# First keys and the first two groups' queries turned on TensorE into place, the rest of the setup inside the attention

### What does this kernel compute?

```python
proj = quant4(x) @ ternary_weight(Wqkv_w).T + Wqkv_b
q = proj.reshape(B, N, h, dk).transpose(0, 2, 1, 3)
k = proj.reshape(B, h, N, dk)
v = proj.reshape(B, h, N, dk)
q, k = (rotary(q, N), rotary(k, N))
ql, kl = (q @ U, k @ U)
att = jnp.einsum('bhnr,bhmr->bhnm', ql, kl) / math.sqrt(dk)
y = jax.nn.softmax(att, axis=-1) @ v
y = y.transpose(0, 2, 1, 3).reshape(B, N, d)
attn = quant4(y) @ ternary_weight(Wo_w).T
x = _layernorm(x + attn)
x = _layernorm(x + _L0_ffn_ref(x, ...))   # five ternary linear layers, 256 to 1024 and back
```

### Which lines change?

The first half of group 0's keys is rotated, its high part copied into two places of a tile `rot3` and the low part into a third, and TensorE turns the whole (KD) into the layout of key slot 0, from where it is copied into `KSL`; a store of these rows to DRAM stays, issued later. The first four heads' queries are rotated on VectorE ahead of the keys (QH), and both Q0 steps put their result straight into `QSL`. GpSimd's rotation of all queries, QT_, QG, QS, the second half of group 0's keys and the quantising, projection and rotation of the later groups have new places in the attention; the constant rows of `KSL` come by DMA from one filled row in place of eight fills. ScalarE takes over the scaling of the first projections. Cut to its core:

```diff
-BEFORE = [(XT, 0, OWN), (PR, 0, OWN), (PR, 1, OWN), (XT, 0, 0), (PR, 0, 0), (PR, 1, 0), (KT_, 0, 0), (QT_, 0, OWN),
-          (Q0, 0, OWN), (KT_, 1, 0), (QT_, 1, OWN), (XT, 0, 1), (QG, 0, OWN), (QS, 0, OWN)]
-WARMED = {(PR, 0, 0): 3, (KT_, 0, 0): 14}
-SETUP_AT = {0: (PR, 0, 1), 1: (PR, 1, 1), 5: (KT_, 0, 1), 6: (KT_, 1, 1), 8: (QG, 1, OWN), 9: (QS, 1, OWN),
-            10: (XT, 0, 2), 11: (PR, 0, 2), 12: (PR, 1, 2)}
-for _g in range(2, G):
+BEFORE = [(XT, 0, OWN), (PR, 0, OWN), (PR, 1, OWN), (XT, 0, 0), (PR, 0, 0), (PR, 1, 0), (QH, 0, OWN), (Q0, 0, OWN),
+          (XT, 0, 1), (KD, 0, 0), (KD, 1, 0)]
+BANKS_BEFORE = (7, 0, 1, 2, 3, 4, 5, 7, 5, 6, 4)
+SETUP_AT = {0: (KD, 2, 0), 1: (KT_, 1, 0), 2: (KD, 3, 0), 3: (PR, 0, 1), 4: (PR, 1, 1), 6: (KT_, 0, 1), 9: (KT_, 1, 1),
+            10: (Q0, 1, OWN), 13: (XT, 0, 2), 14: (PR, 0, 2), 15: (PR, 1, 2), 18: (KT_, 0, 2), 19: (QT_, 0, OWN),
+            20: (QG, 0, OWN), 21: (QS, 0, OWN), 23: (FO, 0, 0), 24: (KT_, 1, 2), 27: (XT, 0, 3), 28: (PR, 0, 3),
+            29: (PR, 1, 3), 33: (KT_, 0, 3), 36: (KT_, 1, 3), 38: (FO, 0, 1), 39: (QT_, 1, OWN), 40: (QG, 1, OWN),
+            41: (QS, 1, OWN), 42: (XT, 0, 4), 43: (PR, 0, 4), 44: (PR, 1, 4), 49: (KT_, 0, 4), 51: (KT_, 1, 4)}
+ROTATE_AT = {4: [(1, 0)], 6: [(1, 1)], 16: [(2, 0)], 21: [(2, 1)], 30: [(3, 0)], 33: [(3, 1)], 45: [(4, 0)], 49: [(4, 1)]}
+QUANTISE_AT = {10: 2, 24: 3, 36: 4, 51: 5}
...
+        def rotate_queries(pool, s, i):
+            h = slice(i * H // 2, (i + 1) * H // 2)
+            mine = qown[:, :, h, :]
+            for row, op in ((alpha[:, 0, :], ALU.mult), (bias[:, :], ALU.add)):
+                s.did(pool.tensor_tensor(mine, mine, row.rearrange("p (h f) -> p h f", f=DK)[:, h, :].unsqueeze(1).to_broadcast(
+                    [P, TQ, H // 2, DK]), op))
                 s.settle()
-                t = products_of(TPQ, i)
-                rotary_products(pool, s, t, qown[:, :, h, :], cos, sin)
-                rotary_sums(pool, t, qrot[:, :, h, :], qrot_ready)
-                pool.wait_ge(qrot_ready, 2 * i + 2)
+            cos, sin = (rotq[:, k, :, :].unsqueeze(2).to_broadcast([P, TQ, H // 2, HALF]) for k in range(2))
+            t = products_of(TPQ, 0)
+            rotary_products(pool, s, t, mine, cos, sin)
+            rotary_sums(pool, t, qrot[:, :, h, :], qrot_ready)
+            pool.wait_ge(qrot_ready, 2 * i + 2)
+        def rotate_few_queries(v, s):
+            for src, row, op in ((qown[:, :, 0:FEW, :], alpha[:, 0, :], ALU.mult), (qfew, bias[:, :], ALU.add)):
+                s.did(v.tensor_tensor(qfew, src, row.rearrange("p (h f) -> p h f", f=DK)[:, 0:FEW, :].unsqueeze(1).to_broadcast(
+                    [P, TQ, FEW, DK]), op))
+                s.settle()
+            cos, sin = (rotq[:, k, :, :].unsqueeze(2).to_broadcast([P, TQ, FEW, HALF]) for k in range(2))
+            rotary_products(v, s, few_products, qfew, cos, sin)
+            rotary_sums(v, few_products, qfew_rot, few_ready)
...
+            if g == 0:
+                s.did(v.tensor_tensor(projected[:, :, c, :], projected[:, :, c, :], multiplied, ALU.mult))
+                s.settle()
             v.tensor_tensor(V17[:, g * TQ:(g + 1) * TQ, c, 0:DK], projected[:, :, c, :], added, ALU.add).then_inc(proj_saved, 1)
             v.wait_ge(proj_saved, 2 * g + i + 1)
             if g:
                 v.wait_ge(rot_ready, 4 * g)
+            if (g, i) == (0, 1):
+                v.wait_ge(setup_full, USE[QH, 0, OWN] + 1)
             t = products_of(TP, i)
             rotary_products(v, s, t, V17[:, g * TQ:(g + 1) * TQ, c, 0:DK], rotk[:, 0, :, c, :], rotk[:, 1, :, c, :])
...
+            elif what == KD:
+                if i == 0:
+                    pe.wait_ge(rot_set, 1)
+                    pe.wait_ge(hi_saved, 2)
+                    pe.wait_ge(lo_ready, 1)
+                for k in range(4):
+                    for e in range(GH):
+                        ins = pe.matmul(bank[64 * e:64 * e + 64, k * P:(k + 1) * P],
+                                        rot3[:, 2 * e + k % 2, 2 * i + k // 2, :].bitcast(F32), ident[:, :], start=True, stop=True,
+                                        tile_position=(0, 64 * e))
+            elif what == QH:
+                pe.wait_ge(few_ready, 2)
+                for k in range(TQ):
+                    ins = pe.matmul(bank[0:FEW * DK, k * P:(k + 1) * P], qfew_rot[:, k, :, :].rearrange("p h f -> p (h f)"),
+                                    ident[:, :], start=True, stop=True)
...
+            elif what == PR:
+                to = qown[:, :, :, :].rearrange("p t h f -> p t (h f)") if g == OWN else xq[:, TURN[g] % 2, :, :]
+                for t in range(2):
+                    ins = act.activation(to[:, 2 * i + t, :], bank[:, t * D:(t + 1) * D], ACT.Copy,
+                                         scale=maxima_of(g)[:, 2, 2 * i + t:2 * i + t + 1])
+                ins.then_inc(scaled, 1)
+            elif what == QH:
+                r = slice(0, FEW * DK)
+                act.copy(qT[r, 0, :], bank[r, :]).then_inc(qT_copied, 1)
+                act.activation(qabs[r, 0, :], bank[r, :], ACT.Abs).then_inc(qT_copied, 1)
             elif what == Q0:
                 act.copy(QSL[:, 0, :], bank).then_inc(q_high, 1)
+            elif what == KD:
+                act.copy(KSL[:, 0, i * QW:(i + 1) * QW], bank).then_inc(k_direct, 1)
...
+        def store_direct_keys(eng):
+            eng.wait_ge(setup_read, USE[KD, 3, 0] + 1)
+            for e in range(GH):
+                eng.dma_start(KSD[0, 0, :, 0:2 * DK, e * 256:(e + 1) * 256].rearrange("c f k -> f c k"),
+                              KSL[64 * e:64 * e + 2 * DK, 0, :].bitcast(F32).rearrange("f (c k) -> f c k", c=H // 2)).then_inc(k_out[0], 16)
         def load_keys(eng, g, i):
             eng.wait_ge(k_out[i], 32 * (g + 1))
             if g >= 2:
@@ -549,7 +621,7 @@
                 eng.wait_ge(scores_ready, KT * (g - 2) + KT // 2 * (i + 1))
...
         def scores_pe(pe, pair):
             g, kt = divmod(pair, KT)
-            if kt % 16 == 0:
-                pe.wait_ge(k_in[g % 2][kt // 16], 64 * (g // 2 + 1))
-            if kt == 0 and g in (1, G // 2):
+            if g == 0 and kt < KT // 2:
+                if kt in (0, 4):
+                    pe.wait_ge(k_direct, kt // 4 + 1)
+                if kt in (8, 12):
+                    pe.wait_ge(setup_read, USE[KD, kt // 4, 0] + 1)
+            elif kt % 16 == 0:
+                pe.wait_ge(k_in[g % 2][kt // 16], 64 * (g // 2 + (g % 2 or kt // 16)))
+            if pair == KT // 2:
+                pe.wait_ge(shift_in, 32)
+            if kt == 0 and g < 2:
+                pe.wait_ge(setup_read, USE[Q0, g, OWN] + 1)
+            if kt == 0 and g in (2, G // 2):
                 pe.wait_ge(q_in[g // 4], 64)
             score_matmuls(pe, g, kt, pair % SLOTS, (2 * g + kt // 16) % KSLOTS, SROWS).then_inc(scores_ready, 1)
...
-            keep_warm(pe, MISC, tokens, 5)
...
+            sp.wait_ge(shift_rows, 1)
+            last = KSLOTS - 1
+            for row, to in ((PARTS, slice(1, last)), (64 + PARTS, slice(1, KSLOTS))):
+                sp.dma_start(KSL[row:row + 1, to, :].bitcast(F32),
+                             KSL[PARTS:PARTS + 1, last:KSLOTS, :].bitcast(F32).to_broadcast([1, to.stop - to.start, KI])).then_inc(shift_in, 16)
             sp.dma_start(W[1][:, :, :], a["Wo"].rearrange("(c p) d -> p c d", p=P)).then_inc(W_in[1], 16)
+            load_x(sp, 2)
+            store_keys(sp, 0, 1)
+            load_keys(sp, 0, 1)
+            store_direct_keys(sp)
+            store_values(sp, 0)
+            load_x(sp, 3)
             for i in range(2):
-                store_keys(sp, 0, i)
-                load_keys(sp, 0, i)
+                store_keys(sp, 1, i)
+                load_keys(sp, 1, i)
+            store_values(sp, 1)
+            store_keys(sp, 2, 0)
+            load_keys(sp, 2, 0)
             store_queries(sp, 0)
             load_queries(sp, 0)
-            store_values(sp, 0)
-            for g in range(1, G):
-                if g + 1 < G:
-                    load_x(sp, g + 1)
+            store_keys(sp, 2, 1)
+            load_keys(sp, 2, 1)
+            store_values(sp, 2)
+            load_x(sp, 4)
+            for i in range(2):
+                store_keys(sp, 3, i)
+                load_keys(sp, 3, i)
+            store_values(sp, 3)
+            load_x(sp, 5)
+            store_queries(sp, 1)
+            load_queries(sp, 1)
...
-            for slot in range(KSLOTS):
-                if slot == 2:
-                    rotate_queries(pool)
-                for e in range(GH):
-                    if slot + e:
-                        pool.wait_ge(shift_rows, 2 * slot + e)
-                    pool.memset(KSL[64 * e + 32:64 * e + 64, slot, :].bitcast(F32), SHIFT).then_inc(shift_rows, 1)
-                pool.wait_ge(shift_rows, 2 * slot + 2)
+            pool.memset(rot3[:, :, :, PARTS:64].bitcast(F32), SHIFT).then_inc(rot_set, 1)
```

(163 more changed lines are left out.)

68 lines of the change are left out of this document (30 added, 38 removed).

### Where does the old version spend its time?

One profiled execution on the slowest core, in us unless ns is written; L12 is line 12 of the kernel. 1 busy time (PEld: TensorE's weight loads), 2 busy tenths in 40 slices (PEclk: granted clock), 3 DMA queues, 4 the chain that ended last, 5 costly groups with the idle time before them and its releaser, 6 DMA issues.

```text
span 404.9 us, 6183 instructions; the slowest of 8 cores (400.9 to 404.9 us)
## 1 busy us (share of the span) xinstructions
PE 363.6 (90%) x2296; PEld 167.2 (41%) x2296; DVE 228.3 (56%) x488; ACT 277.9 (69%) x324; POOL 40.8 (10%) x52
## 2 busy tenths in 40 slices
PE   1645897999999999999999999999976999999992
PEld 1422332333333333323323324223223788888881
DVE  6788377365365365367376172000849695746774
ACT  1503398599999999999899999999972541212130
POOL 8198000000000000000000000600032000000000
PEclk9985699899999999999999999999996999999997
DMA  7304656947936906906904903999049300000001
GB/s 209 97 0 99 136 133 219 179 142 194 140 110 173 191 6 168 181 20 161 201 9 120 171 26 110 168 321 326 15 108 302 123 2 0 1 2 0 2 0 57
DMA packets 30510, 46.81 MB, mean 116 GB/s; under 512 B 2700, under 2 KB 21164, under 8 KB 30474
## 3 DMA queue, kind: packets, MB, share of 16 engines
q1 hardware_dynamic: 27114, 34.63, 39.6%
q0 software_dynamic: 3216, 11.67, 9.9%
q10 hardware_dynamic: 144, 0.07, 0.1%
HBM read 31.90 MB, written 14.45 MB: 114 GB/s over the span
## 4 chain that ended last, share of the span: by engine, by line
PE 71%; DVE 12%; DMA 7%; ACT 4%; issue 2%; SPq 2%; DVEq 0%; ACTq 0%
PE PS L599 26%; PE PS L591 18%; PE PS L762 14%; PE PS L747 4%; DMA KSD<-khl 3%; ACT PB L640 3%; PE PS L431 2%; PE PS L408 2%; PE PS L399 2%; DMA xg<-in_x 2%; DMA QSD<-W 2%; DVE TP L338 2%; PE PS L394 1%; ACT xq L1156 1%; SPq L542 1%
## 5 line engine op out<-in xcount | busy, mean ns | idle before, releaser
L640 ACT ACTIVATE PB<-PS 128x1024 f32<-128x1024 f32 x256 | 238.7, 1082 | 17.1 <-PE PS L591 17.1
L599 PE MATMUL PS<-PB,values 128*17 128x512 f32 x1024 | 135.6, 601 | 1.6 <-ACT PB L640 0.9
L591 PE MATMUL PS<-QSL,KSL 49*128 49x512 f32 x512 | 100.8, 463 | 0.1
L591 PEld LDWEIGHTS PS<-QSL,KSL 49*128 49x128 f32 x512 | 42.3, 185 | 117.9 <-ACT PB L640 115.2
L811 ACT ACTIVATE hf_r<-PS,s 128x512 f32<-128x512 f32 x16 | 10.8, 690 | 45.7 <-PE PS L762 45.7
L599 PEld LDWEIGHTS PS<-PB,values 128*17 128x17 f32 x1024 | 17.1, 95 | 36.1 <-issue 30.2
L762 PE MATMUL PS<-hidden_a_r,h_r 128*128 128x512 f32 x128 | 29.2, 389 | 0.0
L762 PE MATMUL PS<-hidden_b_r,h_r 128*128 128x512 f32 x128 | 29.2, 389 | 0.0
L705 POOL DMA_DIRECT2D w_r<-in_mlp x6 | 3.4, 571 | 252.5 <-DMA KSD<-khl 215.8
L467 DVE SCALAR_TENSOR_TENSOR xq<-PS,mx,alpha 128x256 f32<-128x256 f32 x32 | 13.9, 479 | 23.0 <-PE PS L399 23.0
L762 PEld LDWEIGHTS PS<-hidden_a_r,h_r 128*128 128x128 f32 x128 | 24.0, 188 | 5.0
(11 more groups left out here) (138 smaller groups left out, 317.7 us busy)
## 6 DMA issues: line engine op xcount, KB each, us to landing
KSD<-khl SPq DMA_DIRECT2D x32, 256.0 KB
KSL<-KSD SPq DMA_DIRECT2D x32, 256.0 KB, 5.9
h_r<-in_mlp POOLq DMA_DIRECT2D x16, 512.0 KB, 14.5
VSD<-values SPq DMA_DIRECT2D x8, 544.0 KB, 9.5
xg<-in_x SPq DMA_DIRECT2D x8, 512.0 KB, 9.1
KSL<-KSD SPq DMA_DIRECT2D x32, 128.0 KB, 7.2
w_r<-in_mlp POOLq DMA_DIRECT2D x6, 512.0 KB, 12.3
QSD<-qhl SPq DMA_DIRECT2D x4, 256.0 KB
```

The source lines that it names most:

```text
L591: ins = pe.matmul(PS[:, 2 * slot + e, :], KSL[r, key_slot, kt % 16 * P:(kt % 16 + 1) * P], QSL[r, g, :], start=True, stop=True, tile_posit ...
L599: ins = pe.matmul(ACC[i * 32:i * 32 + VW, :], V17[:, TQ * g + 2 * e + odd, unit, :], probs[odd][:, e * QW:(e + 1) * QW], start=unit == 0, ...
L640: act.activation(PB[:, pair % RING, :], PS[:, slot:slot + 2, :].rearrange("p a b -> p (a b)"), ACT.Exp).then_inc(probs_ready, 1)
```

### How fast was the old version?

| what | value |
|---|---|
| time, median of 3 runs | 406.54 us (406.31 to 406.75) |
| time of the profiled execution | 407.09 us |
| its span on the slowest core (core 3) | 404.9 us (others 400.9 to 403.2) |
| busy: PE, DVE, ACT, POOL | 363.6, 228.3, 277.9, 40.8 us |
| exponentials on ScalarE (line 640), busy | 238.7 us, 256 of them |
| chain of waits by engine | PE 71%, DVE 12%, DMA 7%, ACT 4% |
| ScalarE busy, slices of 10.1 us from the start, in tenths | 1 5 0 3 3 9 8 5 9 9 9 9 |
| granted TensorE clock, same slices, in tenths | 9 9 8 5 6 9 9 8 9 9 9 9 |

### What happened to the run time?

The edit cost 2.4% of the run time.

The kernel is slower: 417.74 us (median, 416.64 to 417.87) against 406.64 us (406.31 to 408.62) in runs beside it, ratio 1.0235, 95% interval 1.02 to 1.0269. The profiled execution took 417.78 us, with a span of 414.5 us on core 3. Executions in which the cores of a die ran some per cent longer at a lower granted clock are left out of all comparisons here.

The account below looks back on a forecast made before the run. The prediction took ScalarE's exponentials to set the attention's pace, after a setup waiting for the first keys. Its terms, -14 +5 -4 and 1 for a cold clock, gave -12 to -13 us: 394 us, range 389 to 400.

Parts of the forecast that it names:

- The start: Setup before the attention: first keys skip their 15 us DRAM trip, first exponential at 34 us, 14 us earlier.
- The stall for group 0's second half: Early attention: second half of first keys, still through DRAM, lands about 53 us, due about 47; 4 to 6 us lost.
- The old stall of about 4 us: ScalarE half busy at 71 to 81 us, some 4 of its 17.1 us idle; should mostly vanish.
- Quantising: VectorE work inside the attention: claimed to hide behind ScalarE, with no time entered in the sum.
- The moved work itself: Added PE work inside the attention: claimed to hide behind ScalarE, with no time entered in the sum.
- The strongest other way: Single SP queue: second half and both halves of group one each stall 5 us or more; 409 us; slower given 0.04.

### Why was the prediction wrong?

The forecast was 394 us (389 to 400); the kernel took 417.74 us. One step of it failed above all: that work moved into the attention would hide behind ScalarE's exponentials. It was a term put at nothing, and the attention grew by 22.3 us. (A unit below is two pairs of scores with their exponentials, a group 16 units; there are 8 groups.)

- **The start, forecast 14 us earlier: right in kind, too large.** The median core's first exponential moved from 47.3 to 35.6 us (11.7 us; 10.3 on the slowest core, 47.8 to 37.5). The DRAM trip is off that path, and the rotation's products fell from 3.99 to 1.43 us. What is missing lies at the initial loads, which the sum left out: the identity now queues behind the own tokens and landed at 9.2 us, not 3.4, and TensorE's first turn of tokens began 2.8 us later (median; 3.5 on the slowest core). With the two loads swapped the first exponential came only 0.7 us (median) to 1.5 us (slowest core) earlier, because the own tokens then landed last.
- **The stall for group 0's second half, forecast 4 to 6 us: right in size, in part by luck.** These keys still go through DRAM. With their scores made from the first half's slot, the first group took 38.8 and not 44.5 us: 5.7 us. The ratio to before fell from 1.0235 to 1.0063. But the keys were forecast to land at 53 us and to be due at 47; on the slowest core they landed at 58.7 and TensorE ran out of other scores at 53.8. Both came about 6 us late, and the two errors cancelled.
- **The old stall of about 4 us, forecast to vanish: mis-sized, and a worse one came.** ScalarE's 17.1 us of idle time before held 3.9 us ahead of the first exponential. The stall itself was 3.5 us on the slowest core and 2.4 on one other, and the other six cores had none, so taking it away gained nothing on the median core.
- **Quantising, forecast to hide: 6.6 us of the attention.** "Added PE and VectorE work inside the attention hides behind ScalarE" took VectorE's mean load for its timing. TensorE takes its steps in the order of the program, so a setup step whose input isn't ready holds back all scores behind it. GpSimd's rotation of the queries starts in units 10 and 24, exactly when VectorE quantises the next group's tokens. The scaling of one group took 2.9 and 3.5 us beside GpSimd and 1.14 without, and TensorE waited 3.15 and 3.08 us. With the rotations left out the kernel's ratio to before was 1.0043, and with only the times shifted so that the two do not meet, all work kept, 1.0067 (410.8 us): 7 us of the attention each.
- **The moved work itself, forecast to cost nothing: the deepest part of the error.** In the kernel before, TensorE was busy for 31.0 of the 31.0 us from 115 to 146 us, and the chain of waits of the page before is 71% PE and 4% ACT: TensorE, not ScalarE, set the pace of the groups with setup. Per unit, value sums follow each other after 1.64 us where TensorE alone sets the time, and two exponentials take 1.88; the 0.24 us left, 3.8 us a group, are used up by a group's five setup steps and the fold of its predecessor's sums, 4.2 us of matmuls in that stretch. Adding 5.2 us of turns to the kernel before made it 5.5 us slower (3.6 to 7.3), and the six groups in which they lie 5.2 us longer. What the change moved in is about 6.5 us of TensorE, added from the rows after: three turns of 0.58, two of the direct keys' of 1.02, one query step of 1.3, and 1.5 for the remaining query steps. With both large causes of waiting left out at once, the attention was still 10.0 us longer than before, and TensorE's busy time over the first four groups 6.1 us and its idle time 3.5 us longer; most of the idle time is short waits for VectorE's results. This last split is read from the traces, not isolated by a run.
- **The strongest other way** that the prediction named was that both the second half and group 1's keys stall in one SyncE queue, with TensorE at half clock in the gaps, 409 us. The second half did stall, but group 1's keys did so on two cores of eight only, once the other stalls were gone. The half clock was there, as a consequence of the gaps: the granted clock was 0.79 to 0.87 in the ten-microsecond stretches from 50 to 90 us, where before had 0.83 to 1.00. Over the first group it was 0.90 in the median core, and 1.00 with both causes left out, with 4.0 us less of busy time for the same matmuls in the first four groups.

The sum, by medians over the cores: -11.7 at the start, +5.7 for the second half through DRAM, about +6.6 for quantising beside GpSimd (12.3 for the two together), +6.1 for TensorE work moved in, +3.5 for shorter waits of TensorE, and 0.4 that is not assigned: +10.6 us, against 11.1 measured.

The main cause: a setup that was cut by 11.7 us was paid for by an attention 22.3 us longer (247.5 to 269.8 us). Of this, 12.3 us are shown by runs to be three waits of in-order TensorE and the slower clock behind the first two: for keys through DRAM, and twice for tokens that VectorE quantised while GpSimd held it up. The other 10.0 us are work and short waits put into groups in which TensorE had no room.

GpSimd's hold on VectorE shows by operation: the scalings from SBUF slowed about threefold and the rounding from 0.69 to 1.10 us, but the maximum over the same tokens took 1.22 us beside GpSimd and without it. The Trainium skill, "SBUF — State Buffer", section "Who interferes with whom", says that `tensor_scalar` in a two-port mode takes a port pair shared with GpSimd, and that `tensor_reduce` on trn2 never contends. By that rule, the trace agrees on both; no row shows in which mode the scalings ran.

### What carries over to other kernels?

Before moving work behind an engine that is "the bottleneck", look whether the next engine has gaps in a steady stretch, not at its waits in total. In the trace of before TensorE's weight loads waited 115 us for ScalarE, but its matmuls left no gap in 31 us, and 5.2 us more of work cost 5.5. Place a step in an in-order stream only where its input has long been ready on a bad day, and count the producer's time with its neighbours at work. Starting one quantising two units earlier, and one of GpSimd's rotations only after the next group's tokens were turned, gave back 7 us without removing an instruction. And look at all cores before a stall of the slowest is entered in a sum: the old one was absent on six of eight.

### What did the runs show of the hardware that was not expected?

- VectorE's scaling of 128x256 floats from SBUF took 0.35 us alone and up to 1.15 us (minimum 0.345, maximum 1.146) while GpSimd ran its two-input products; the maximum over 128x1024 took 1.22 us either way.
- A store and reload through DRAM for one half of the keys took 13.5 us: low half ready at 45.2 us, loads issued from 50.1, in place at 58.7. Issuing its four loads alone took 4.3 us.
- Copies of the first own tokens on ScalarE's queue, 512 KB, took 7.5 to 7.9 us to land at the program's start, and the identity of 64 KB behind it 7.95 us; ahead of it, 3.3 us.
- A wait of 4.9 us and one of 3.15 us were each followed by some 5 us at a granted clock of 0.50, a wait of 3.08 us, on the same core, by none.
